# A two-layer channel-mixing kernel on eight cores: from 128x128 products to four 64x64 tiles of TensorE, with both layers' row phases together

**Trace summary.** The page is one execution under the profiler, slowest core; times in us unless marked ns, Lnnn a source line. Parts: engine busy times, 40 slices in busy tenths (PEclk is TensorE's granted clock), DMA queues, the critical chain, the costliest instruction groups (busy, mean ns, idle before and its releaser), DMA issues.

```text
span 524.6 us, 9820 instructions; the slowest of 8 cores (512.9 to 524.6 us)
## 1 busy us (share of the span) xinstructions
PE 485.9 (93%) x4152; PEld 481.0 (92%) x4152; DVE 349.1 (67%) x253; ACT 300.9 (57%) x394; POOL 142.7 (27%) x105
## 2 busy tenths in 40 slices
PE   8567999969999699999999869999999989999996
PEld 8557999959999699999999869999999989999996
DVE  3484379748784537984776366896478466896476
ACT  4224795527955359655994437635763548635750
POOL 2506699300000008999400002200221002200210
PEclk9879999979999889999999989999999999999999
DMA  8589620242999992221799991000399991000298
GB/s 195 159 232 303 175 89 2 71 68 64 294 320 308 288 262 103 88 64 47 199 306 283 265 323 51 2 0 1 99 317 330 316 329 57 2 1 1 67 290 285
DMA packets 86443, 87.31 MB, mean 166 GB/s; under 512 B 10368, under 2 KB 84352, under 8 KB 86400
## 3 DMA queue, kind: packets, MB, share of 16 engines
q1 hardware_dynamic: 85248, 86.40, 56.7%
q10 hardware_dynamic: 1152, 0.29, 0.3%
HBM read 52.59 MB, written 34.08 MB: 165 GB/s over the span
## 4 chain that ended last, share of the span: by engine, by line
PE 69%; DMA 14%; SPq 5%; ACT 5%; DVE 4%; issue 2%; ACTq 1%; DVEq 0%
PE prod L482 69%; DMA tile<-x_tiles 11%; ACT ring L439 5%; SPq L287 2%; DMA dve_factors<-k_factors 2%; DVE ring L386 2%; SPq L316 1%; DVE dve_factors L189 1%; ACTq L275 1%; SPq L293 1%; SPq L275 1%; DMA columns<-pieces 1%; DVE dve_diag L187 1%; SPq L263 0%; DVE pieces L201 0%
## 5 line engine op out<-in xcount | busy, mean ns | idle before, releaser
L482 PE MATMUL prod<-tile,ring 128*128 128x128 f32 x4096 | 477.1, 277 | 33.1 <-DVE ring L386 17.5
L482 PEld LDWEIGHTS prod<-tile,ring 128*128 128x128 f32 x4096 | 472.4, 191 | 37.9 <-DVE ring L386 21.4
L446 ACT ACTIVATE tile<-prod 128x1024 f32<-128x1024 f32 x128 | 131.1, 1024 | 182.1 <-PE prod L482 180.4
L397 DVE TENSOR_TENSOR tile<-prod,tile 128x1024 f32<-128x1024 f32 x125 | 152.9, 1223 | 83.0 <-PE prod L482 79.5
L386 DVE TENSOR_TENSOR ring<-k_table,mask 128x2048 f32<-128x2048 f32 (+1 forms) x49 | 92.5, 1912 | 55.8 <-DMA k_table<-columns 33.6
L386 DVE TENSOR_TENSOR ring<-q_table,mask 128x2048 f32<-128x2048 f32 (+1 forms) x48 | 91.1, 1925 | 10.7 <-PE prod L482 10.7
L439 ACT ACTIVATE ring<-q_table,same_e 128x384 f32<-128x384 f32 (+1 forms) x128 | 84.5, 860 | 9.3 <-PE prod L482 9.3
L439 ACT ACTIVATE ring<-k_table,same_e 128x384 f32<-128x384 f32 (+2 forms) x136 | 84.9, 819 | 8.3 <-PE prod L482 7.6
L187 POOL TENSOR_TENSOR pool_diag<-same_m,pool_factors 128x512 f32<-128x512 f32 (+1 forms) x17 | 18.5, 1087 | 136.6 <-DMA pool_factors<-q_factors 128.9
L378 POOL TENSOR_TENSOR ring<-q_table,same_e 128x1024 f32<-128x1024 f32 x8 | 15.7, 1957 | 128.0 <-PE prod L482 128.0
L378 POOL TENSOR_TENSOR ring<-k_table,same_e 128x1024 f32<-128x1024 f32 x7 | 13.7, 1957 | 94.1 <-PE prod L482 94.1
(11 more groups left out here) (18 smaller groups left out, 7.1 us busy)
## 6 DMA issues: line engine op xcount, KB each, us to landing
tile<-x_tiles SPq DMA_DIRECT2D x64, 512.0 KB, 10.1
out_tiles<-tile SPq DMA_DIRECT2D x61, 512.0 KB, 9.7
pool_factors<-q_factors SPq DMA_DIRECT2D x16, 560.0 KB, 6.9
k_table<-columns SPq DMA_DIRECT2D x62, 128.0 KB, 4.8
out_tiles<-tile SPq DMA_DIRECT2D x6, 256.0 KB, 3.3
dve_factors<-k_factors SPq DMA_DIRECT2D x24, 35.0 KB, 2.9
columns<-pieces SPq DMA_DIRECT2D x4, 128.0 KB, 1.8
dve_factors<-k_factors ACTq DMA_DIRECT2D x8, 35.0 KB, 6.6
```

The costliest lines, as they stand in the source:

```text
L397: dve.tensor_tensor(there, products(tile, p, b), there, ALU.add).then_inc(dve_evac, 1)
L446: act.activation(tile_of(tile, p, b), products(tile, p, b), ACT.Copy).then_inc(act_evac, 1)
L482: last = pe.matmul(prod[:, g % SLOTS, j, :], ring[:, step % RINGS, s * GROUP + j, :, :].rearrange("p n e -> p (n e)"), cols, start=True, s ...
```

**Starting point.**

- time, median of 3 (lowest to highest): 524.44 us (521.71 to 542.07)
- span of the profiled execution, slowest core: 524.6 us
- PE busy: 485.9 us (93%)
- DVE busy: 349.1 us (67%)
- ACT busy: 300.9 us (57%)
- POOL busy: 142.7 us (27%)
- moved by DMA: 87.31 MB, mean 166 GB/s
- chain that ended last: PE 69%, DMA 14%, SPq 5%, ACT 5%, DVE 4%

**Computes.**

```python
wI = w + jnp.eye(w.shape[-1], dtype=w.dtype)
ret = jnp.einsum('BGMTS,GMN->BGNTS', x, wI)
hq = jnp.einsum('BGMTS,BTGIM->BGITS', x, qw1)
ret = ret + jnp.einsum('BGITS,BTGIM->BGMTS', hq, qw2)
hk = jnp.einsum('BGMTS,BSGIM->BGITS', x, kw1)
ret = ret + jnp.einsum('BGITS,BSGIM->BGMTS', hk, kw2)
ret = ret + x * qdd.transpose(0, 2, 3, 1)[:, :, :, :, None]
ret = ret + x * kdd.transpose(0, 2, 3, 1)[:, :, :, None, :]
```

**Change tried.**

- Products are 64x64. A tile still has 128 partitions, but as two halves of 16 channels x 4 lanes. Each product of before is two matmuls, one for each half of the rows of the array. Layer 0's phases write the half that they read (stream "own"), layer 1's the other one ("swap"), so that the two streams use the four different quarters of the array.
- The order of the work: q0 and q1 of a tile run together, matrix by matrix, q1 three groups behind; k1 of a tile and k0 of the next run together, k0 one group behind. Only the first k0 and the last k1 run alone. k phases go backwards in alternate tiles.
- A group has 4 products (one PSUM bank, 7 in use), where it had 8 (3 slots). Each stream has a ring of two steps of 16 matrices.
- The buffers are `inner` (64 pairs of columns) and `outer` (88 pairs). A tile's x lies in 64 pairs of `outer`, alternately at its start and its end; 40 pairs are shared by both places. A load of x into a shared chunk waits for the store of the tile before it. 6 of the 16 chunks lie in the part that is not shared.
- All spreads are by VectorE, 1,024 elements per partition for a step; ScalarE copies the products of k0 and q1, VectorE adds those of q0 and k1, as before.
- The k matrices lie whole in SBUF (one table for each layer), loaded in two parts for each phase; results leave in two stores per chunk.

```diff
-GROUP = 8
-STEP = 32
-SLOTS = 3
+HALF = P // 2
+LANES = 4
+UNITS = 4
+STEP = 16
+CHUNK_PAIRS = 4
+SHARED_PAIRS = 40
+BANKS = 7
 RINGS = 2
+Q_LAG = 3
+K_LAG = 1
...
+    rounds = [[(0, "k0", n)] for n in range(GROUPS)]
+    for tile in range(len(TILES)):
+        for n in range(GROUPS + Q_LAG):
+            rounds.append([(tile, "q0", n)] * (n < GROUPS) + [(tile, "q1", n - Q_LAG)] * (n >= Q_LAG))
+        for n in range(GROUPS + K_LAG * (tile < LAST)):
+            rounds.append([(tile, "k1", n)] * (n < GROUPS) + [(tile + 1, "k0", n - K_LAG)] * (n >= K_LAG and tile < LAST))
...
+        def spread_all(stream, at, of_e):
+            shape = [P, STEP, M, LANES]
+            return (ring[stream][:, at % RINGS, :, :, :],
+                    table_of(*streams[stream][at]).rearrange("p j (n o) -> p j n o", o=1).broadcast_to(shape),
+                    of_e[:, :].rearrange("p (a b e) -> p a b e", a=1, b=1).broadcast_to(shape), ALU.mult)
...
+            def load_x(tile, c):
+                if tile:
+                    shift = (base_of(tile) - base_of(tile - 1)) // CHUNK_PAIRS
+                    if 0 <= c + shift < CHUNKS:
+                        sp.wait_ge(stored[c + shift], tile * 32)
+                    elif tile > 1:
+                        sp.wait_ge(stored[c], (tile - 1) * 32)
...
+                leaving = [block_of(tile, "k1", n) // CHUNK_GROUPS for n in range(0, GROUPS, CHUNK_GROUPS)]
+                for n, c in enumerate(leaving):
+                    store(tile, c)
+                    if n >= 2 and tile < LAST and n - 2 < CHUNKS - free:
+                        load_x(tile + 1, coming[free + n - 2])
...
+            for some in rounds:
+                for group in some:
+                    tile, ph, n = group
+                    if ph in ("q0", "k1"):
+                        if n == 0:
+                            dve.wait_ge(*evac_wait((tile, "k0" if ph == "q0" else "q1", GROUPS - 1)))
+                        dve.wait_ge(multiplied, finished(*group))
+                        there = tile_of(*group)
+                        dve.tensor_tensor(there, products(*group), there, ALU.add).then_inc(dve_evac, 1)
+                for group in some:
+                    for stream, at in next_spreads(*group):
+                        spread(stream, at)
...
+                for j in range(UNITS):
+                    for group in some:
...
+                        for half in range(HALVES):
+                            there = half if stream == "own" else HALVES - 1 - half
+                            rows = slice(half * HALF, (half + 1) * HALF)
+                            cols = src[rows, one // SB, :, one % SB] if ph[0] == "k" else src[rows, :, one, :]
+                            last = pe.matmul(
+                                prod[there * HALF:(there + 1) * HALF, bank(*group), j, :],
+                                ring[stream][rows, at % RINGS, one - first_matrix(tile, ph, n // STEP_GROUPS), :, :]
+                                .rearrange("p n e -> p (n e)"), cols, start=True, stop=True)
+                        if j == UNITS - 1:
+                            last.then_inc(multiplied, 1)
```

More of the change, by code:

```diff
@@ L53, in build @@
     PIECE = SIDE // E
[L54 to L63, removed]
+    LANE_SETS = E // LANES
+    TILES = [(s, bl) for s in range(LANE_SETS) for bl in range(BLOCKS)]
@@ new lines, in build, with finished, bank, evacuated @@
+    place = {group: at for at, group in enumerate(g for some in rounds for g in some)}
+    def finished(tile, ph, n):
+        return place[tile, ph, n] + 1
+    def bank(tile, ph, n):
+        return place[tile, ph, n] % BANKS
+    def evacuated(tile, ph, n):
+        return ph in ("q0", "k1"), count_of[tile, ph, n]
+    count_of = {}
+    for kinds in (("q0", "k1"), ("k0", "q1")):
+        for at, group in enumerate(g for g in place if g[1] in kinds):
+            count_of[group] = at + 1
+    by_place = list(place)
@@ new lines, in backwards, with block_of, stream_of @@
+    def backwards(tile, ph):
+        if ph == "k0":
+            return tile % 2 == 1
+        return ph == "k1" and tile % 2 == 0
+    def block_of(tile, ph, n):
+        return GROUPS - 1 - n if backwards(tile, ph) else n
+    streams = {"own": [(t, ph, s) for t in range(len(TILES)) for ph in ("k0", "q0") for s in range(STEPS)],
+               "swap": [(t, ph, s) for t in range(len(TILES)) for ph in ("q1", "k1") for s in range(STEPS)]}
+    def stream_of(ph):
+        return "own" if ph in ("k0", "q0") else "swap"
@@ L64, in build, with spreader, first_matrix @@
+    def spreader(stream, at):
+        if stream == "own" and at == 0:
+            return "dve"
+        return "dve"
+    def first_matrix(tile, ph, s):
+        return SIDE - STEP * (s + 1) if backwards(tile, ph) else STEP * s
     items = {
-        "dve": [("first", early)] + [("piece", (layer, bl)) for layer, bl in ((0, 0), (1, 0), (0, 1), (1, 1))],
-        "pool": [("first", late)] + [("rows", (h, layer, r)) for h in range(HALVES) for layer in range(LAYERS)
-                                     for r in range(ROUNDS)],
-    }
@@ L71, in chunks_of @@
[L71 to L79, removed]
+        "dve": [("first", 0)] + [("piece", (layer, bl)) for layer, bl in ((0, 0), (1, 0), (0, 1), (1, 1))],
@@ L81, in build @@
+        "pool": [("first", 1)] + [("rows", (s, layer, r)) for s in range(LANE_SETS) for r in range(STEPS)
+                                  for layer in range(LAYERS)],
+    }
     with ExitStack() as ctx:
@@ L86, in sem @@
             return ctx.enter_context(nc.semaphore(name))
[L88 to L94, removed]
+        inner = sb("inner", [P, PAIRS, SIDE, SB])
+        outer = sb("outer", [P, 2 * PAIRS - SHARED_PAIRS, SIDE, SB])
@@ L100, in build @@
[L100 to L106, removed]
+        pool_factors = sb("pool_factors", [P, DEPTHS, STEP, FACTORS])
@@ L125, in build @@
         dve_evac = sem("dve_evac")
[L126 to L139, removed]
@@ L141, in wait_spread, with evac_wait, filled_by, wait_phase_spread @@
-        def wait_spread(eng, step):
-            for _, slots in chunks_of(step):
-                eng.wait_ge(*filled_by(step, slots[0]))
+        def evac_wait(group):
+            by_dve, count = evacuated(*group)
+            return (dve_evac if by_dve else act_evac), count
+        def filled_by(stream, at):
+            b = spreader(stream, at)
+            return filled[stream][b], sum(spreader(stream, o) == b for o in range(at + 1))
+        def wait_phase_spread(eng, tile, ph):
+            stream = stream_of(ph)
+            last = {}
+            for s in range(STEPS):
+                at = streams[stream].index((tile, ph, s))
+                last[spreader(stream, at)] = at
+            for at in last.values():
+                eng.wait_ge(*filled_by(stream, at))
@@ new lines, in products, with k_loads, table_wait @@
+        def products(tile, ph, n):
+            v = prod[:, bank(tile, ph, n), :, :]
+            if ph[0] == "k":
+                return v.rearrange("p (a w) t -> p a t w", w=SB)
+            return v.rearrange("p t (a w) -> p a t w", w=SB)
+        def k_loads(tile, ph):
+            return tile + 1
+        def table_wait(eng, tile, ph, s):
+            if ph[0] == "q":
+                eng.wait_ge(*built_by("pool", "rows", (TILES[tile][0], LAYER[ph], s)))
+            elif (tile, ph) == (0, "k0") and s < 2:
+                eng.wait_ge(built["dve" if s == 0 else "pool"], 1)
+            else:
+                part = first_matrix(tile, ph, s) * 2 // SIDE
+                eng.wait_ge(k_loaded[LAYER[ph]][part], k_loads(tile, ph) * 16)
@@ L163, in factors_there @@
         def factors_there(b, i):
-            depth = DEPTHS[b]
-            return factors_loaded[b][i % depth], sum(factor_dmas(b, o) for o in range(i % depth, i + 1, depth)) * 16
+            dmas = [{"first": HALVES, "piece": E, "rows": 1}[items[b][o][0]] for o in range(i % DEPTHS, i + 1, DEPTHS)]
+            return factors_loaded[b][i % DEPTHS], sum(dmas) * 16
         def make(eng, b, i):
             kind, what = items[b][i]
-            count = {"first": STEP // 2, "piece": PIECE, "rows": STEP}[kind]
@@ new lines, in load_x @@
+            def load_x(tile, c):
+                if tile:
[4 more added lines that the diff above has]
+                        sp.wait_ge(stored[c], (tile - 1) * 32)
+                if (tile, c) == (1, CHUNKS - 1):
+                    for n in range(LAYERS * BLOCKS):
+                        sp.wait_ge(saved[n], 32)
+                first = base_of(tile) + c * CHUNK_PAIRS
+                sp.dma_start(outer[:, first:first + CHUNK_PAIRS, :, :].rearrange("p a t w -> p a (t w)"),
+                             strips(x, tile, c)).then_inc(x_loaded[tile % 2][c], 16)
@@ new lines, in store @@
+            def store(tile, c):
+                first = base_of(tile) + c * CHUNK_PAIRS
+                for n in range(GROUPS):
+                    if block_of(tile, "k1", n) // CHUNK_GROUPS == c:
```

(109 more changed lines are left out.)

354 lines of the change are left out of this document (146 added, 208 removed).

**Predicted.** VectorE (some 346 us) was to replace TensorE as the bound, with x loads and shared-chunk transfers setting some stages. 50 + 166 + 165 + 32 + 8 = 421 us, less a little for faster chunks: 412 us, range 375 to 465 us.

**Effect.** Change in run time: -9.8%.

The changed kernel takes 472.75 us (median of 4 runs, 469.95 to 475.70) against 523.14 us before: a ratio of 0.9017, with a 95% interval of 0.8955 to 0.9079. It is about 10% faster, but slower than the forecast of 412 us and than its range (375 to 465 us). Of the kernel before, one execution (542.07 us) ran in a slower state in which some cores are granted a lower clock, as did one in the first experiment (462.09 us); ratios and their intervals leave such executions out. The span of the profiled execution is 468.2 us.

What follows compares the result with a forecast made beforehand.

Steps and rivals of the forecast that it cites:

- The estimate for TensorE: Whole kernel: with four quarters side by side, 8,192 records on 64x64 tiles cost TensorE 240 to 320 us.
- the forecast's own sum of 421 us: All stages: first k0 50, q stages 166, k stages 165, last k1 32, last store 8 us.
- The first k0: Start of the kernel: waits for its x, 8.4 MB at 214 GB/s, and ends near 50 us.
- A q stage: q0 with q1 of a tile: 32 VectorE additions and 16 spreads, 41.5 us, four times 166 us.
- The three k stages: k1 with the next tile's k0: VectorE 41.5 us, DMA 43 us, shared chunks make about 55 us each, 165 us.
- what the forecast took off the sum for chunks that would land faster: After the sum: a little off 421 us for chunks landing faster in a quieter queue, giving 412 us.
- The term for the shared chunks of x: k stages: store of 9.7 us, then load of 10.1 us, five chunks ahead at most; about 55 us a stage.
- The rival named in the prediction: TensorE: quarters overlap only two at a time, records take 475 us, kernel about 525 us or more; no separate chance given.

Runs made afterwards that it cites:

- the first experiment: Changed kernel with only SyncE's queue order changed: six late row-factor loads of tile 1 issued between k1's stores; 455.65 us, ratio 0.856 to the kernel before.

**Why the prediction was wrong.**

The main cause of the measured gain was forecast. Where two streams run together, four 64x64 tiles work side by side: four matmul records pass in 110 ns, where a product of before was 2 records at 116 ns each. TensorE's busy time fell from 485.9 to 331.1 us, and two phases run in the time of VectorE's work, where before each phase had TensorE's time to itself (477.1 us over 16 phases, 30 us a phase). This is read from the two traces; no run paired the phases with 128x128 products. The estimate for TensorE, 240 to 320 us, was a little low. In the q stage of the last tile (q0 and q1 together), where little else interferes, it is seen plainly: the stage took 39.3 us, against the 41.5 us that 32 additions and 16 spreads make by the durations of before. The Trainium skill, "TensorEngine Tiling (Array Packing)", "PSUM Bottleneck", says that after a fourfold speedup of TensorE the copies out of PSUM may become the bottleneck. VectorE was busy for 37.0 of those 39.3 us, so this stage agrees in part: only the additions, about 22 us, read PSUM, and the rest are spreads.

But the forecast was 412 us and the result 472.75 us, because three of its steps took the stages to be bound by VectorE and by the DMA of x and results alone. In the profiled span of 468.2 us, against the forecast's own sum of 421 us:

- The first k0 (run alone, ahead of all stages) was to end near 50 us, by the rate at which x arrives. It ended at 78.4 us (+28). VectorE works in order and stood 36 us waiting for the factors of column tables that only later phases need, with the spreads of k0 behind. Without those factor loads the first k0 ended at 65.7 us; what VectorE waited for next was the loading and the saving of the column tables themselves, 10 us each. The step also counted too few bytes: 16.1 MB passed in those 78.4 us, not the 8.4 MB of the first tile's x. How the remaining 15 us or so divide between these waits and bytes, no run shows.
- A q stage (q0 and q1 of a tile together) was to take 41.5 us, four times. The first took 50.1 us (+9). It needs a row table from GpSimd for each spread, and GpSimd makes one in 4 us. With one of GpSimd's five operations a table left, it took 42.2 us. The other three were 42.2, 45.4 and 39.3 us. GpSimd's 142.7 us in the profile before were left out of the sum; they had not bounded anything while a phase took 30 us, and did once the phases ran in pairs.
- The three k stages (k1 of a tile with k0 of the next) were to take about 55 us each. Two were 49.7 and 49.8 us, the third 75.1 (+20). The kernel has one in-order queue for stores, x and factors, and the stores of the second tile stood behind factor loads that waited for GpSimd: the first store left 30 us after the stage began, and TensorE had 28.4 us with nothing to do. With only the order of that queue changed the stage took 54.7 us, and the kernel fell from 0.9017 to 0.856 of the time before. This is the largest of the three costs that an edit took away, some 20 us.

With these three waits taken away together the kernel took 436.04 us, 0.8197 of the time before, which would be 428.8 us at the 523.14 us of before. So they account for 37 to 43 of the 61 us between forecast and result. Of the rest, 9 us are what the forecast took off the sum for chunks that would land faster: no term of the sum called for it. In the span of that run, 433.8 us against the sum's 421, the first k0 is still 15 us over and the q stages of the second and third tile are 13 us over, against some 15 us under in the other stages; that the sum came so close is in part luck, as these errors cancel.

The term for the shared chunks of x, 55 us a k stage by a round trip of store and load, was about right in size (49.7 and 49.8 us), and in kind only in part. That the stores' traffic costs the time is shown: with three quarters of the stores of the first three tiles left out the k stages took 43.0 to 45.4 us, where they had taken 49.8 to 54.3 us with the three waits gone. But in the first of these stages TensorE hardly waited for x: 0.5 us, against 11 us of idle time for which the trace names no releaser (means of the eight cores of the changed kernel). In the third it was 5 us for x and 7 us without a releaser.

The rival named in the prediction, quarters that overlap only two at a time, happened only where one stream runs alone, in the first k0 and the last k1. In the stages that run in pairs, TensorE's array time was not what held them back: with the three waits gone and half the columns in each matmul, which took away a quarter of its busy time, the ratio went from 0.8197 to 0.8044, and the two intervals overlap.

What the three waits leave open is why the q stages of the second and third tile take longer than that of the last. On the slowest core they were 48 us against 39; as means of the eight cores 45.4 and 45.7 us against 39.7. It is not the stores' traffic (45.7 and 45.1 us with a quarter of the stores). TensorE has 6.9 and 5.3 us of idle time in them for which the trace names no releaser, and 1.3 us in the last; that is most of the difference, and the last section says what stands beside this idle time.

**What to carry to other kernels.**

When a change takes the bounding engine's work down by half, go through everything that was slack before with the new, shorter stages: here it was tables of a side engine at 4 us each, small loads at the start, and one queue that holds stores, loads and waits for that side engine in one order. An in-order queue passes the slowest wait in it on to everything behind; ask for each transfer that the next stage needs what stands ahead of it, and when that will be released. A sum of busy times by stage gives the floor only (it was right to 2 us where little else was in flight), so a forecast needs a term for each such wait, or a range that reaches up and not down. Tiles of the array pay only when there is work for all of them at the same time: where one of the two streams ran alone, a product cost what it had cost before. And look at more than the slowest core before explaining a stage: in one run a stage that took 48 us on the slowest core took 44 us in the mean of the eight.

**What the hardware showed that was not expected.**

TensorE's idle time without a releaser grew from almost nothing before to 35.3 us ahead of its matmuls in the changed kernel (27.9 to 38.5 us over the cores). The kernel before has no such wait ahead of its matmuls, and this one ahead of its weight loads:

```profile
PEld prod L482 <- issue: 11.3, 13, 1.9
```

The changed kernel has twice the number of TensorE's instructions, and the instruction queue moved 65 blocks in place of 33. After the first 80 us the changed kernel has 13 gaps of over 2 us between matmul starts, and in 9 of them an instruction block arrives; the 8 of these for which the trace names no releaser end 1.3 to 1.5 us after the block. Over all eight cores there are 96 such pieces of idle time of over 1 us, 19 to 31 us a core, and each of the 96 ends 1.15 to 1.65 us after a block has arrived, where chance would put about one in twelve (61 blocks in 388 us). The kernel before has none. The Trainium skill, "Runtime: NRT & Kernel Launch", section "Instruction fetch mechanics", says that instructions are refilled in 16 KiB blocks and that crossing a border is mostly hidden; the size agrees (1.06 MB in 65 blocks), and in these gaps it is not hidden. This makes late instructions the likely cause. No run changed the fetch alone, so it is not shown by experiment. With a quarter of the stores of the first three tiles the idle time in sum stayed about the same (38.4 to 35.3 us, means of the cores), while its pieces of over 2 us fell from 18.5 to 10.2 us a core.

With 64 columns a matmul the granted clock averaged 0.63 to 0.76 in the second k stage and its neighbours, between the two levels of 1.2 and 2.4 GHz, where it had been 0.89 to 0.94 with 128 columns. TensorE was busy for 28 to 29 us of each of these stages instead of 38, and the stages were no longer than before (45.3 to 52.7 us, against 48.2 to 54.3). Here TensorE had slack, and the lower clock together with the fewer columns cost no time that can be seen; what the clock alone costs, the run does not tell.
